# Layer 1 of a three-layer decoder: four batches in a loop, or one written-out pipeline of 32 attention tiles

## The edit

The loop over the batches is gone. One function writes an order of work for all four batches, and each engine walks through it and issues its own part. After the projections of batch 0, every attention tile is followed by two pieces of the next batch's projections (`extra`), one ahead of the tile's product with V and one behind it. The tiles come in the order 7, 4, 6, 3, 5, 2, 1, 0. The projections and the transposed probabilities share a ring of three PSUM banks. q, k, V and the residual have two buffers each. The splits of the weights and of batch 0's x are made inside the fold. The low part of x moves from VectorE to GpSimd, the constant row is added to the residual by GpSimd and no longer to V, V is split in pieces of 128x512 straight from PSUM, and the normalisation of a row is one ScalarE instruction with a scale and a shift, where VectorE computes the shift (128x1).

```diff
-    WmT, Mv, cb, bn_scale, bn_shift = (keep[k] for k in ("WmT", "Mv", "cb", "bn_scale", "bn_shift"))
+    Wqk, Mv, x, cb, bn_scale, bn_shift = (keep[k] for k in ("Wqk", "Mv", "x", "cb", "bn_scale", "bn_shift"))
...
+                act.wait_ge(c_in, 112)
+                act.wait_ge(wm_done, 2)
+                nc.scalar.activation(Wqk[0][:, :, :], WmT[:, :, 0:2 * C], ACT.Copy).then_inc(Wqk_hi, 1)
+                act.wait_ge(first_in, 48)
+                for c in range(CHUNKS):
+                    for k in range(CT):
+                        cols = slice(c * CHUNK, (c + 1) * CHUNK)
+                        nc.scalar.activation(x[0][:, k, cols], keep["xT"][:, k, cols], ACT.Copy).then_inc(x_hi, 1)
+                nc.scalar.activation(keep["identb"][:, :], ident[:, :], ACT.Copy)
+                nc.scalar.activation(keep["maskb"][:, :], keep["maskf"][:, :], ACT.Copy)
+                act.wait_ge(fold_ps, 1)
+                nc.scalar.activation(Mv[0][:, :, :], psM[:, :].rearrange("p (k e) -> p k e", k=CT), ACT.Copy).then_inc(Mv_hi, 1)
...
+                for c in range(CHUNKS):
+                    for k in range(CT):
+                        cols = slice(c * CHUNK, (c + 1) * CHUNK)
+                        pool.wait_ge(x_hi, CT * c + k + 1)
+                        nc.gpsimd.tensor_tensor(x[1][:, k, cols], keep["xT"][:, k, cols], x[0][:, k, cols].bitcast(F32), ALU.subtract).then_inc(x_lo, 1)
...
+                dve.wait_ge(Wqk_hi, 1)
+                nc.vector.tensor_tensor(Wqk[1][:, :, :], WmT[:, :, 0:2 * C], Wqk[0][:, :, :].bitcast(F32), ALU.subtract)
...
-                nc.vector.tensor_copy(Mv[:, :, :], psM[:, :].rearrange("p (k e) -> p k e", k=CT))
                 nc.vector.tensor_copy(cb[:, :], psX[:, 0:C])
+                dve.wait_ge(Mv_hi, 1)
+                nc.vector.tensor_tensor(Mv[1][:, :, :], psM[:, :].rearrange("p (k e) -> p k e", k=CT), Mv[0][:, :, :].bitcast(F32), ALU.subtract)
...
+ORDER1 = (7, 4, 6, 3, 5, 2, 1, 0)
+UNITS1 = B * NT
+RING1 = 3
+
+
+def pieces1(t):
+
+    return [(g, min(4, t + 1 - g)) for g in range(0, t + 1, 4)]
+
+
+def attention_order1():
+
+    def projections(b):
+        return [("qk", b, c, d) for c in range(CHUNKS) for d in range(2 * CT)] + [("v", b, tt) for tt in range(NT // 2)]
+
+    def inputs(b):
+        return [("x", b, c, k) for c in range(CHUNKS) for k in range(CT)] if b < B else []
+
+    order = projections(0) + inputs(1) + [("s", 0), ("s", 1)]
+    for u in range(UNITS1):
+        b, pos = divmod(u, NT)
+        extra = projections(b + 1)[2 * pos:2 * pos + 2] if b + 1 < B else []
+        order += [("t", u, i) for i in range(len(pieces1(ORDER1[pos])))]
+        if u + 2 < UNITS1:
+            order.append(("s", u + 2))
+        order += extra[0:1] + [("pv", u)] + extra[1:2]
+        if pos >= 6:
+            order += inputs(b + 2)[2 * (pos - 6):2 * (pos - 5)]
+    return order
...
-            with nc.Fori(0, B) as b:
...
+            ring = [s.ps(f"ring{i}", [P, 512]) for i in range(RING1)]
+            psO = s.ps("psO", [P, 2, C])
...
+                    def take(name):
+                        i = at[name]
+                        if i >= RING1:
+                            pe.wait_ge(dve_read, i - RING1 + 1)
+                        return bank(name)
...
+                    def scores(u):
+                        b, t = u // NT, tile_of(u)
+                        pe.wait_ge(qk_lo, PROJ * (b + 1))
+                        if u >= 2:
+                            pe.wait_ge(exp_done, u - 1)
...
+                    def weighted(u):
+                        b, t = u // NT, tile_of(u)
+                        pe.wait_ge(dve_read, max(last_piece(u), projected(b)) + 1)
+                        if u >= 2:
+                            pe.wait_ge(y_done, u - 1)
+                        for j in range(t + 1):
+                            last = mm3(nc, psO[:, u % 2, :], [z[:, u % 2, j * P:(j + 1) * P] for z in probT],
+                                       [z[:, j, :] for z in V[b % 2]], j == 0, j == t)
+                        last.then_inc(o_ps, 1)
+
+                    does = {"qk": project_qk, "v": project_v, "s": scores, "t": transpose_p, "pv": weighted}
+                    for what, *which in order:
+                        if what in does:
+                            does[what](*which)
...
+                    def softmax(u):
+                        w, n = (tile_of(u) + 1) * P, u % (2 * NT)
+                        act.wait_ge(max_done, u + 1)
+                        if u >= 2:
+                            act.wait_ge(slot_ps, last_piece(u - 2) + 1)
+                        nc.scalar.activation(prob[:, u % 2, 0:w], psS[u % 2][:, 0:w], ACT.Exp,
+                                             bias=nmax[:, n:n + 1], accum_out=rsum[:, n:n + 1]).then_inc(exp_done, 1)
+
+                    def normalise(u):
+                        n, y = u % (2 * NT), xn[u // NT % 2][:, tile_of(u), :]
+                        act.wait_ge(shift_done, u + 1)
+                        nc.scalar.activation(y, y, ACT.Identity, bias=shift[:, n:n + 1], scale=rstd[:, n:n + 1]).then_inc(ln_done, 1)
+
+                    def finish(u):
+                        if u >= 2:
+                            normalise(u - 2)
...
+                    def x_low(b, c, k):
+                        cols = slice(c * CHUNK, (c + 1) * CHUNK)
+                        pool.wait_ge(x_hi, CHUNKS * CT * (b - 1) + CT * c + k + 1)
+                        nc.gpsimd.tensor_tensor(x[1][:, k, cols], xT[:, k, cols], x[0][:, k, cols].bitcast(F32), ALU.subtract).then_inc(x_lo, 1)
+
+                    def add_bias(b, pos):
+                        t = ORDER1[pos]
+                        if b > 0:
+                            pool.wait_ge(xn_in[b % 2], 16 * ((b + 1) // 2))
+                        nc.gpsimd.tensor_tensor(xn[b % 2][:, t, :], xn[b % 2][:, t, :], cb[:, :], ALU.add).then_inc(xb_done, 1)
...
+                    def qk_low(b, c, d):
+                        name, n = ("qk", b, c, d), PROJ * b + 2 * CT * c + d
+                        hi, lo = [z[:, d % CT, c * CHUNK:(c + 1) * CHUNK] for z in (q if d < CT else kk)[b % 2]]
+                        dve.wait_ge(act_read, at[name] + 1)
+                        if n >= 2:
+                            dve.wait_ge(qk_lo, n - 1)
+                        nc.vector.tensor_scalar(qk_whole[:, n % 2, :], bank(name)[:, :], bn_scale[:, d:d + 1], bn_shift[:, d:d + 1],
+                                                ALU.mult, ALU.add).then_inc(dve_read, 1)
+                        dve.wait_ge(dve_read, at[name] + 1)
+                        nc.vector.tensor_tensor(lo, qk_whole[:, n % 2, :], hi.bitcast(F32), ALU.subtract).then_inc(qk_lo, 1)
+
+                    def v_low(b, tt):
+                        name, (hi, lo) = ("v", b, tt), [z[:, 2 * tt:2 * tt + 2, :] for z in V[b % 2]]
+                        dve.wait_ge(act_read, at[name] + 1)
+                        nc.vector.tensor_tensor(lo, bank(name)[:, :].rearrange("p (i c) -> p i c", i=2), hi.bitcast(F32), ALU.subtract).then_inc(dve_read, 1)
+
+                    def p_low(u, i):
+                        name, (g, n) = ("t", u, i), pieces1(tile_of(u))[i]
+                        hi, lo = [z[:, u % 2, g * P:(g + n) * P] for z in probT]
+                        dve.wait_ge(act_read, at[name] + 1)
+                        nc.vector.tensor_tensor(lo, bank(name)[:, 0:n * P], hi.bitcast(F32), ALU.subtract).then_inc(dve_read, 1)
+
+                    def row_max(u):
+                        n = u % (2 * NT)
+                        dve.wait_ge(s_ps, u + 1)
+                        nc.vector.tensor_reduce(nmax[:, n:n + 1], psS[u % 2][:, 0:(tile_of(u) + 1) * P], X, ALU.max, negate=True).then_inc(max_done, 1)
+
+                    def shifts(u):
+                        n = u % (2 * NT)
+                        dve.wait_ge(rstd_done, u + 1)
+                        nc.vector.scalar_tensor_tensor(out=shift[:, n:n + 1], in0=mv[:, n, 0:1], scalar=-1.0, in1=rstd[:, n:n + 1],
+                                                       op0=ALU.mult, op1=ALU.mult).then_inc(shift_done, 1)
+
+                    def residual(u):
+                        n, y = u % (2 * NT), xn[u // NT % 2][:, tile_of(u), :]
+                        dve.wait_ge(exp_done, u + 1)
+                        nc.vector.reciprocal(rinv[:, n:n + 1], rsum[:, n:n + 1]).then_inc(rinv_done, 1)
+                        if u >= 1:
+                            shifts(u - 1)
+                        dve.wait_ge(rinv_done, u + 1)
+                        dve.wait_ge(xb_done, u + 1)
+                        dve.wait_ge(o_ps, u + 1)
+                        nc.vector.scalar_tensor_tensor(out=y, in0=psO[:, u % 2, :], scalar=rinv[:, n:n + 1], in1=y,
+                                                       op0=ALU.mult, op1=ALU.add).then_inc(y_done, 1)
+                        dve.wait_ge(y_done, u + 1)
```

(133 more changed lines are left out.)

236 lines of the change are left out of this document (41 added, 195 removed).

## The program it belongs to

```python
Wm_attn = W_attn + (lora_attn_A @ lora_attn_B).reshape(W_attn.shape)
xa = jnp.einsum('btc,dc->btd', x, Wm_attn)
mean = xa.mean(axis=(0, 1)); var = xa.var(axis=(0, 1))
xa = (xa - mean) * jax.lax.rsqrt(var + EPS) * bn_gamma + bn_beta
q, k, v = jnp.split(xa, 3, axis=-1)
att = jnp.einsum('btc,bsc->bts', q, k) * scale
att = jax.nn.softmax(jnp.where(causal[None], att, -jnp.inf), axis=-1)
y = jnp.einsum('bts,bsc->btc', att, v)
y = jnp.einsum('btc,dc->btd', y, W_proj)
Wm_proj = W_proj + (lora_proj_A @ lora_proj_B).reshape(W_proj.shape)
y = jnp.einsum('btc,dc->btd', y, Wm_proj)
x = layernorm(x + y)
```

## The kernel as it stood

| | |
|---|---|
| median of 3 executions | 2402.1 us |
| lowest and highest | 2390.95 and 2410.24 us |
| the profiled execution | 2394.15 us |
| its span | 2392.4 us |
| PE, TensorE matmul | 2100.4 us busy (88%) |
| PEld, TensorE weight load | 1598.5 us (67%) |
| DVE, VectorE | 1519.5 us (64%) |
| ACT, ScalarE | 1118.9 us (47%) |
| POOL, GpSimd | 311.2 us (13%) |

### Profiler output for the unedited kernel

How to read it: one execution, slowest core, us unless ns; L and a number is a source line. 1 busy time by engine, 2 the same in 40 slices (tenths; PEclk the granted TensorE clock), 3 DMA queues, 4 the chain that set the end, 5 groups by cost and what they waited for, 6 DMA issues and landing times. The chain is left out here.

```text
span 2392.4 us, 37016 instructions
## 1 busy us (share of the span) xinstructions
PE 2100.4 (88%) x13428; PEld 1598.5 (67%) x13428; DVE 1519.5 (64%) x3321; ACT 1118.9 (47%) x1996; POOL 311.2 (13%) x410
## 2 busy tenths in 40 slices
PE   8677787999999999999936999998999998398888
PEld 7566674888888888888824454554555554277777
DVE  1666664677676776767734665765775684367777
ACT  0333332787776876867701454454554556100000
POOL 0001100000000000000011012122030020223333
PEclk9788897999999999999966899998998998688888
DMA  4111103000000000000023213122221320211110
GB/s 137 36 53 53 53 9 103 7 10 19 1 19 1 19 19 1 10 1 10 10 78 53 45 28 54 28 63 46 36 46 30 52 46 2 94 40 48 53 53 18
DMA packets 72678, 88.47 MB, mean 37 GB/s; under 512 B 15240, under 2 KB 63440, under 8 KB 72272
## 3 DMA queue, kind: packets, MB, share of 16 engines
q1 hardware_dynamic: 71392, 85.74, 14.3%
q10 hardware_dynamic: 1136, 0.73, 0.1%
HBM read 44.22 MB, written 16.78 MB: 25 GB/s over the span
## 5 line engine op out<-in xcount | busy, mean ns | idle before, releaser
L1701 DVE TENSOR_REDUCE soft_mx<-soft_bank 128x1 f32<-128x512 f32 (+3 forms) x640 | 373.5, 629 | 154.4 <-PE soft_bank L1456 116.8
L1598 ACT ACTIVATE soft_pT<-soft_psS 128x1024 f32<-128x1024 f32 (+3 forms) x384 | 303.8, 812 | 187.9 <-PE soft_psS L1488 153.4
L970 DVE TENSOR_TENSOR attn_pT<-attn_ring,attn_pT 128x512 fp32r<-128x512 f32 (+1 forms) x320 | 218.4, 683 | 134.1 <-ACT attn_pT L900 134.0
L1448 PE MATMUL soft_bank<-keep_ks,soft_qs 48*128 48x512 f32 (+3 forms) x768 | 240.5, 438 | 38.7 <-DMA keep_ks<-soft_qk 18.6
L900 ACT ACTIVATE attn_pT<-attn_ring 128x512 fp32r<-128x512 f32 (+1 forms) x320 | 194.2, 607 | 135.6 <-PE attn_ring L848 68.7
L948 DVE TENSOR_REDUCE attn_nmax<-attn_psS 128x1 f32<-128x616 f32 x256 | 203.5, 796 | 55.8 <-PE attn_psS L83 54.1
L1482 PE MATMUL soft_psS<-soft_qs,keep_ks 49*128 49x512 f32 (+3 forms) x768 | 213.2, 424 | 22.5 <-DMA soft_qs<-soft_mT 14.0
L1448 PEld LDWEIGHTS soft_bank<-keep_ks,soft_qs 48*128 48x128 f32 x768 | 111.9, 197 | 162.1 <-DVE soft_mx L1701 77.0
L890 ACT ACTIVATE attn_prob<-attn_prob,attn_rinv 128x616 f32<-128x616 f32 x256 | 203.6, 831 | 0.0
L881 ACT ACTIVATE attn_prob<-attn_psS,attn_nmax 128x616 f32<-128x616 f32 x256 | 200.2, 786 | 5.6 <-DVE attn_nmax L948 5.0
L848 PE MATMUL attn_ring<-keep_ident,attn_prob 128*128 128x128 f32 (+1 forms) x1280 | 191.2, 272 | 1.0 <-DVE attn_pT L970 0.6
(11 more groups left out here) (281 smaller groups left out, 4500.9 us busy)
## 6 DMA issues: line engine op xcount, KB each, us to landing
soft_qs<-soft_qk SPq DMA_DIRECT2D x192, 64.0 KB, 2.3
keep_ks<-soft_qk SPq DMA_DIRECT2D x192, 64.0 KB, 2.4
keep_xT<-in_xT SPq DMA_DIRECT2D x5, 1024.0 KB, 5.9
keep_xs<-in_x SPq DMA_DIRECT2D x5, 1024.0 KB, 5.2
keep_xs<-x_layer SPq DMA_DIRECT2D x5, 1024.0 KB, 6.2
keep_x1s<-x_attended SPq DMA_DIRECT2D x5, 1024.0 KB, 5.6
keep_xns<-x_layer SPq DMA_DIRECT2D x5, 1024.0 KB, 8.0
fold_x_all<-in_x SPq DMA_DIRECT2D x4, 1024.0 KB, 13.5
```

What stands on the lines that cost most here:

```text
L970: nc.vector.tensor_tensor(pT[1][0:rows, g % PT_RING, :], ring[at["p", u, j] % RING][0:rows, :], pT[0][0:rows, g % PT_RING, :].bitcast(F32) ...
L1448: last = nc.tensor.matmul(ps[:, i * wd:(i + 1) * wd], qs[G % RING3][rows, z, t * P:(t + 1) * P], ks[G % RING3][rows, z, c * CHUNK:c * CHUN ...
L1598: nc.scalar.activation(pT[:, (2 * u + z) % 4, :, 0:wd], psS[z][:, :, 0:wd], ACT.Exp, scale=SCALE3).then_inc(exp_done, 1)
L1701: nc.vector.tensor_reduce(heads, bank[at[name] % RING3][:, 0:len(zs) * wd].rearrange("p (z w) -> p z w", w=wd), X, ALU.max).then_inc(dve_r ...
```

## On the chip

Faster: a run takes 3.1% less time than it did.

| | before | after |
|---|---|---|
| median | 2398.7 us (4 executions) | 2325.89 us (4 executions) |
| lowest and highest | 2390.95 and 2410.24 us | 2313.59 and 2330.71 us |
| ratio, 95% interval | | 0.9694 [0.9659, 0.9729] |
| span of the profiled execution | 2392.4 us | 2321.0 us |

A forecast was written before the change was run, and what follows sets the result against it. TensorE was taken to bound layer 1, with VectorE at some 160 us, under it. Four batches at 209 us against 279 gave 70, plus 6 for the fold is 76, trimmed to 72 off 2402: 2330 us, range 2308 to 2354.

The forecast's parts named there:

- the larger of the two mechanisms: Layer 1: dropping the stop between batches, passes opening after 8.7 to 13.4 us without a matmul; the other mechanism fills tile waits.
- a pipeline that never packs fully: Layer 1's total: a few us taken off the summed gain of 76 us, leaving 72 us.
- The splits inside the fold bring the first projection forward by about 6 us: Ahead of layer 1's first projection: an earlier start by about 6 us, given as an estimate.
- Three batches at 50 us each: Layer 1, without the stop and with projections in the attention tiles' waits: three batches at 50 us, against passes of 69.8.
- The bound under it: TensorE in one layer 1 pass at full clock: products of 19 and 22 us plus 4 us of transposes, 45 to 46 us.
- The first batch's projections stay exposed, 20 us: Start of layer 1: the first batch's projections overlap nothing, 20 us with the first softmax.
- The last batch about 39 us: End of layer 1: the last batch has attention alone, about 39 us with its tail.
- 209 us against 279: Layer 1's four batches: exposed projections, three batches and the last batch's attention make 209 us, where 279 stood; 70 us gained.
- The way from there to layer 2, which the sum put at nothing: After layer 1: what follows was taken as untouched, so the sum has no term for it.
- Running its projections at half the clock: Each layer 1 pass before the change: 128x512 products 0.43 us apart, where dense 128x256 ones have 0.12 us.
- The reason given, that the projections fill the waits of the attention tiles: Layer 1's attention tiles: projections fill their waits, which with no stop between batches gives 50 us a batch.
- The strongest way to the other side: Layer 1: shared order and three-bank ring hand VectorE's stops to TensorE; 72 us a batch, 2430 us; slower by over 1%: 0.02.

## Review

### Why the prediction was right, and where its terms were off

Forecast were 2330 us, 72 us less than before; measured were 2325.9 us, 73 us less (ratio 0.9694, interval 0.9659 to 0.9729). The direction holds, and so does the larger of the two mechanisms, the stop between batches that goes away. The close agreement of the totals is partly luck: layer 1 gave 65.9 us where 76 us stood, taken down to 72 for a pipeline that never packs fully, and 5 to 7 us came from stages that the change doesn't touch.

**The main cause** is that TensorE no longer stands still between the batches. From its first projection to the end of layer 1 its idle time fell from 58.9 to 18.5 us, and its 1280 matmuls took 200.5 us in place of 217.1, at a mean granted clock of 0.97 instead of 0.89. Of the idle time, 26.2 us were the three stops between batches, 10.9 the waits for V's copy on VectorE, both gone, and 4.5 a shorter wait for the low part of the probabilities (11.4 us for 15.9). The first projection also starts 10.7 us earlier. Putting parts of the old structure back, one upon another, divides the 65.9 us that layer 1 lost (start of layer 2 in one profiled execution of each):

- 4.8 us: the next batch's projections by each of the first six tiles rather than in one bunch behind the sixth (300.5 us with the bunch, 295.7 with the change). TensorE idles 6.0 us longer with the bunch but is busy 1.7 us less, at a clock of 0.99 for 0.97. A second kernel with the spread order, the one with the normalisation on VectorE, starts layer 2 at 294.5 us.
- 12.6 us: scores and projections of the next batch that run ahead of the end of this one (without them, batch by batch but with nothing to stop an engine, layer 2 starts at 313.1 us and not at 300.5). Of these 5.6 are idle time of TensorE and 6.9 its busy time, at a clock of 0.95 for 0.99.
- 16.2 us: no meeting of all engines at the end of a batch (329.3 us with it).
- 8.5 us: no split of x behind that meeting (337.8 us with it).
- 23.7 us: the rest up to 361.5 us. Of these 10.4 are the earlier first projection, since the splits sit in the fold, and 12 are three batches at 66.3 us for 70.3. Of the 4 us a batch, 2.3 are busy time of TensorE and 1.7 idle time: the waits for V's copy on VectorE (2.7 us a batch) are gone and the stop is 0.9 us shorter, but the waits for the low part of the probabilities are 2.2 us longer. Which part of the change did it was not isolated: the work that left VectorE, V split straight from PSUM, the shared ring and the end of a pass of the loop all differ still. The normalisation did not, for with it back on VectorE alone the kernel took 2324.6 us against 2325.9.

The order of the tiles is not in this list: the last of these variants still runs them as 7, 4, 6, 3, 5, 2, 1, 0, and the kernel before runs 0 to 7. In the changed kernel the old order alone made layer 1 12.0 us longer (2344.7 us against 2325.9 in all), about 6 of them in the last batch, which ends on its largest tile, and 2 behind its last product. What the order is worth without the overlap was not measured, so its share of the 23.7 us is open.

So the stop, the meeting with the split behind it, is 24.7 us, the largest single part, measured in the batch-by-batch order; the 26.2 us of waits at the three stops of the kernel before are of that size. The overlap of two batches, in both its forms, is 17.4 us.

**Step by step.** "The splits inside the fold bring the first projection forward by about 6 us": it came 10.7 us earlier, at 71.34 us and not 82.03. TensorE's idle time ahead of it fell from 13.4 us, the old first pass's wait for its own split of x, to 3.7; the estimate of 6 named no rows. "Three batches at 50 us each": 49.7, 53.6 and 52.1 us between the first tiles' masks, 155.4 in all. The bound under it, 45 to 46 us of matmuls at the full clock, was too low. The changed kernel around one batch at the full clock, with TensorE busy 49.8 of 53 us (327 matmuls, where a batch has 320; the columns are start and end, length, busy us and instructions of TensorE, of its weight loads, of VectorE, ScalarE and GpSimd, granted clock, DMA share, GB/s):

```profile
196.00:249.00 53.00, 49.83 (x327) 43.73 (x327) 37.18 (x89) 25.26 (x52) 15.05 (x21) 1.00 0.12 40
```

Added up by their distances from start to start, the matmuls of that batch take about 48 us. Of the 3 us above the bound, 2 are the 84 products of 512 columns: they stood 0.23 us apart or more, 20.0 us in all, where half of the slow clock's 0.43 had been put, 18.1. Another 1.2 us are the 36 narrower products of the scores, which aren't cheaper in proportion to their columns (those of 128 columns stand 0.11 to 0.14 us apart, about like those of 256), 0.8 are the 156 products of 256 columns, and 0.3 the mask's products, which weren't counted; the transposes took 1.0 us less than was put. Waits make up the rest of the 52 us, 3.2 us. The narrow products:

```profile
278.19 0.30 PE L81 MATMUL attn_psS<-attn_k,attn_q 128*128 128x128 f32 x1
278.33 0.28 PE L82 MATMUL attn_psS<-attn_k,attn_q 128*128 128x128 f32 x1
278.44 0.28 PE L83 MATMUL attn_psS<-attn_k,attn_q 128*128 128x128 f32 x1
```

"The first batch's projections stay exposed, 20 us": 21.9. "The last batch about 39 us": 41.3, from its first mask at 248.6 us to its last normalisation at 290.0. "209 us against 279": 218.6 us against 275.9; four times the pass of 69.8 us counted a stop behind the last batch, which doesn't have one. The way from there to layer 2, which the sum put at nothing, grew from 3.6 to 5.7 us.

"Running its projections at half the clock", said of each pass before, holds for the first four and a half microseconds of a pass's projections; from then on the pitch is 0.23 us. The reason given, that the projections fill the waits of the attention tiles, was right in direction and small: 4.8 us, 12.6 more for running ahead. The 10.9 us of waits for V's copy had no term of their own.

The strongest way to the other side was that the shared order and the three banks would hand VectorE's stops back to TensorE. It didn't come true: waits for a bank are 3.2 us in all. Its figure of 2430 us doesn't follow from its terms either: three batches at 72 us, with 20 us ahead and 39 behind, are 275 us, which with the 6 us of the fold is a time near 2392 us.

**The clock.** In the kernel before TensorE's granted clock falls to 0.50, the 1.2 GHz level, at 139.5 us, behind a stretch with 6 matmuls in 2 us, comes back as the batch ends, falls again in the stop and stays low for four and a half more microseconds of projections:

```profile
136.00:138.00 2.00, 0.61 (x6) 0.38 (x4) 1.90 (x6) 1.08 (x2) 0.55 (x1) 1.00 0.00 0
138.00:140.00 2.00, 1.55 (x11) 1.55 (x12) 0.79 (x3) 0.00 (x0) 0.00 (x0) 0.88 0.00 0
140.00:142.00 2.00, 2.00 (x11) 2.00 (x11) 0.00 (x0) 0.00 (x0) 0.00 (x0) 0.50 0.00 0
...
154.00:156.00 2.00, 2.00 (x6) 1.52 (x6) 0.40 (x1) 0.78 (x1) 0.00 (x0) 0.50 1.09 381
156.00:158.00 2.00, 2.00 (x9) 1.62 (x8) 0.52 (x2) 0.78 (x1) 0.00 (x0) 0.85 0.93 381
```

In the changed kernel, between its first projections and its last tiles, it falls once, for some 3 us at a batch boundary, and is 1.00 from 160 to 280 us. That one fall is most of why its second batch took 53.6 us: in the kernel with the normalisation on VectorE, whose clock stayed at 1.00 there, it took 52.1. The Trainium skill, "TensorE: Matmul & The Clock Gate", Part 1, says of the clock that "the default state is throttled, and activity releases the throttle"; these traces agree, with 0.43 us from one 128x512 product to the next behind a stop and 0.23 us after four and a half microseconds of projections.

### What to carry to other kernels

A loop pass whose engines meet costs more than the meeting: here the last tile's tail, the meeting, the first split of the next pass and the slow clock behind them made 8.7 us without a matmul and four and a half more at half the rate. So first take away the stop and prepare the next pass's inputs during this one (25 us of 66 here), then let the next pass's first scores run ahead of the end (13), and only then spread the remaining work over the tiles (about 5). Count products by their pitch in the trace at the full clock, the wide ones too, and not by halving a slow one or by their columns. Credit work moved off an engine that has a quarter of its time free only after a run with it moved back: for the normalisation it brought nothing. And when parts are put back one upon another, put every one of them back: here the order of the tiles was left out, and with it a part of the last 24 us stays without a cause.

### What the runs showed of the hardware

**The same instructions at another clock.** The attention of layer 3, with the same 5892 matmuls in each kernel, took 838.7 to 858.4 us in the profiled executions. The windows of two variants of the changed kernel, whose orders in layer 1 differ and whose layer 3 is the same (columns as above):

```profile
1172.00:2031.00 859.00, 734.65 (x5892) 416.25 (x5892) 512.57 (x972) 394.45 (x565) 141.10 (x160) 0.87 0.23 43
```
```profile
1161.00:2000.00 839.00, 712.64 (x5892) 406.08 (x5892) 511.97 (x972) 393.77 (x565) 141.11 (x159) 0.90 0.23 44
```

VectorE, ScalarE and GpSimd are busy equally long. TensorE is busy 22 us longer at a mean granted clock of 0.87 than at 0.90. What tips the clock one way or the other there stays open, but it is larger than several of the effects measured here, which is why layer 1 was read from the traces.

**A tiny VectorE instruction beside GpSimd.** The shift of 128x1 takes 0.14 to 0.16 us in 29 of its 32 executions. In the other three it takes 0.75, 0.76 and 0.54 us; these are the three that start while GpSimd runs an addition or subtraction of its own, and each ends within 0.04 us of GpSimd's instruction. From the changed kernel's timeline:

```profile
138.94 0.14 DVE L607 SCALAR_TENSOR_TENSOR attn_shift<-attn_mv,attn_rstd 128x1 f32<-128x1 f32 x1
...
147.81 2.53 POOL L546 TENSOR_TENSOR keep_x<-keep_xT,keep_x 128x512 fp32r<-128x512 f32 x2
...
148.30 0.15 DVE L613 RECIPROCAL attn_rinv<-attn_rsum 128x1 f32<-128x1 f32 x1
148.37 0.75 DVE L607 SCALAR_TENSOR_TENSOR attn_shift<-attn_mv,attn_rstd 128x1 f32<-128x1 f32 x1
...
149.04 0.47 DVE L619 SCALAR_TENSOR_TENSOR keep_xn<-attn_psO,attn_rinv,keep_xn 128x256 f32<-128x256 f32 x1
```

The first of GpSimd's two instructions ends at 149.09 us and the shift at 149.12. The reciprocal, with one input in SBUF, and the sum of 128x256, one of whose two large inputs lies in PSUM, run beside GpSimd as long as they do without it (0.15 us, and 0.48). The Trainium skill, "GPSIMD Engine Reference", Specifications, lists SBUF interfaces "Shared with VectorE (contention with DVE instructions in a 2-port perf mode or with two SBUF inputs)"; the shift has two SBUF inputs, and these rows agree, 0.75 us against 0.14.

**An input split that is placed too early.** At a batch boundary ScalarE, in program order, first makes two high parts of the batch after next, and the copy that TensorE's next product needs stands behind them. TensorE is idle for 1.62 us:

```profile
146.03 1.14 ACT L497 ACTIVATE keep_x<-keep_xT 128x512 fp32r<-128x512 f32 x2
...
147.07 0.26 ACT L516 ACTIVATE attn_probT<-attn_ring 128x128 fp32r<-128x128 f32 x1
147.36 0.29 DVE L597 TENSOR_TENSOR attn_probT<-attn_ring,attn_probT 128x128 fp32r<-128x128 f32 x1 [1.50 <-ACT attn_probT L516]
...
147.71 0.39 PE L81 MATMUL attn_psO<-attn_V,attn_probT 128*128 128x256 f32 x1 [1.62 <-DVE attn_probT L597]
```

At the boundary between the last two batches no high parts stand ahead of the copy, and the same wait is 0.58 us:

```profile
252.39 0.38 PE L81 MATMUL attn_psO<-attn_V,attn_probT 128*128 128x256 f32 x1 [0.58 <-DVE attn_probT L597]
```

So the place of the split costs about 1 us at each of two boundaries. The window behind the first, with the granted clock in the third column from the end:

```profile
148.00:150.00 2.00, 2.00 (x12) 2.00 (x12) 1.94 (x5) 1.58 (x4) 2.00 (x2) 0.56 0.32 106
```

At the second boundary, at 201.3 us, TensorE waits the same 1.62 us and the clock stays at 1.00. What decides between the two was not found.
